# Layer norms moved ahead by one tile and fused in a macaron block (feed-forward, Mamba-2, MLP, feed-forward)

## The edit

Four things are done. In both feed-forward stages and the MLP the layer norm of the next tile is issued between the hidden layer and the second product of the tile before it, into a second set of buffers; the matmul outputs rotate over four PSUM banks instead of two (also in the Mamba stage's two projections), and the MLP's residual tiles are loaded two tiles ahead, on two semaphores, after the last addition of a tile. In the Mamba stage the two layer norms in a row are computed from one pass of statistics (the second's deviation follows from the variance of the first). The weight streams wait for the cast of the piece that they read, beside the casts' order in the queue. Three memsets clear the arenas at the start.

```diff
--- before.py
+++ after.py
@@ -202,7 +203,7 @@
     NA16 = 38912
-    NA32 = 6400
+    NA32 = 6912
     A16 = al("arena16", [128, NA16], F16)
@@ -286,9 +288,14 @@
     B.E("v", lambda e: e.tensor_scalar(P("hb2", 8), P("b2", 8), 0.5, None, ALU.mult), inc=s_v)
+    B.E("v", lambda e: e.memset(A16[:, 0:CAST_OFF], 0.0), inc=s_v)
+    B.E("v", lambda e: e.memset(A16[:, CAST_OFF + 8192:NA16], 0.0), inc=s_v)
+    B.E("v", lambda e: e.memset(A32[:, :], 0.0), inc=s_v)
+    B.dr("v")
     B.E("v", lambda e: e.memset(zer32[:, :], 0.0), inc=s_v)
...
     B.E("v", lambda e: e.memset(oneb[:, :], 1.0), inc=s_v)
+    B.E("v", lambda e: e.memset(eps2b[:, :], EPS * EPS), inc=s_v)
     B.E("v", lambda e: e.memset(zer16[:, :], 0.0), inc=s_v)
@@ -338,14 +345,22 @@
     cache_ready = {}
+    cache_marks = {k: [] for k in cache}
     for i, (key, o, w) in enumerate(cast_jobs):
...
         gd(caststg[sl][:, 0:w], wsrc[key][:, o:o + w], waits=gwait, inc=g_cast[sl])
-        yd(cache[key][:, o:o + w], caststg[sl][:, 0:w],
-           waits=[(g_cast[sl], g_cast[sl].n)], inc=y_wb[sl])
+        dv = yd(cache[key][:, o:o + w], caststg[sl][:, 0:w],
+                waits=[(g_cast[sl], g_cast[sl].n)], inc=y_wb[sl])
+        cache_marks[key].append((o + w, y_wb[sl], dv))
         cache_ready[key] = ((y_wb[0], y_wb[0].n), (y_wb[1], y_wb[1].n))
     CASTS_DONE = ((y_wb[0], y_wb[0].n), (y_wb[1], y_wb[1].n))
+
+    def cache_wait(key, off, w):
+        for end, ctr, val in cache_marks[key]:
+            if end >= off + w:
+                return [(ctr, val)]
+        raise AssertionError("no cache mark")
 
@@ -372,6 +388,7 @@
                     waits += list(self.first_waits)
+                waits += cache_wait(self.key, off, w)
                 if self.cons[sl] is not None:
@@ -398,7 +415,10 @@
 
-    def emit_ln(src_fn, out_fn, nch, w, aff=None, b_sum=4, b_sq=5, src_ready=None):
+    LNr12 = A32[:, LN_BASE - 512:LN_BASE]
+
+    def emit_ln(src_fn, out_fn, nch, w, aff=None, b_sum=4, b_sq=5, src_ready=None,
+                out_guard=None, also_ln2=None):
         nd = float(nch * 128)
@@ -431,19 +451,34 @@
         sv = B.E("s", lambda e: e.activation(LNrstd[:, 0:w], LNrstd[:, 0:w], AF.Exp, scale=-0.5), inc=s_s)
+        if also_ln2 is not None:
+            sv2b = B.E("s", lambda e: e.activation(LNr12[:, 0:w], LNvar[:, 0:w], AF.Ln,
+                                                   scale=1.0 + EPS, bias=eps2b[:, 0:1]),
+                       waits=[(s_v, vv)], inc=s_s)
+            B.dr("s")
+            sv2b = B.E("s", lambda e: e.activation(LNr12[:, 0:w], LNr12[:, 0:w], AF.Exp, scale=-0.5), inc=s_s)
+            B.W("v", [(s_s, sv2b)])
         B.W("v", [(s_s, sv)])
...
         for c in range(nch):
-            B.E("v", lambda e, c=c: e.tensor_tensor(LNmsq[:, 0:w], src_fn(c), LNm[:, 0:w], ALU.subtract), inc=s_v)
+            og = [out_guard] if (out_guard is not None and c == 0) else []
+            B.E("v", lambda e, c=c: e.tensor_tensor(LNmsq[:, 0:w], src_fn(c), LNm[:, 0:w], ALU.subtract),
+                waits=og, inc=s_v)
             B.dr("v")
...
                 wn, bn = aff
-                B.E("v", lambda e: e.tensor_tensor(LNmsq[:, 0:w], LNmsq[:, 0:w], LNrstd[:, 0:w], ALU.mult), inc=s_v)
+                B.E("v", lambda e: e.tensor_tensor(LNvar[:, 0:w], LNmsq[:, 0:w], LNrstd[:, 0:w], ALU.mult), inc=s_v)
                 B.dr("v")
                 last = B.E("v", lambda e, c=c, wn=wn, bn=bn: e.tensor_scalar(
-                    out_fn(c), LNmsq[:, 0:w], Pc(wn, c), Pc(bn, c), ALU.mult, ALU.add), inc=s_v)
+                    out_fn(c), LNvar[:, 0:w], Pc(wn, c), Pc(bn, c), ALU.mult, ALU.add), inc=s_v)
+            if also_ln2 is not None:
+                out2_fn, wn2, bn2 = also_ln2
+                B.E("v", lambda e, c=c: e.tensor_tensor(LNvar[:, 0:w], LNmsq[:, 0:w], LNr12[:, 0:w], ALU.mult), inc=s_v)
+                B.dr("v")
+                last = B.E("v", lambda e, c=c, out2_fn=out2_fn, wn2=wn2, bn2=bn2: e.tensor_scalar(
+                    out2_fn(c), LNvar[:, 0:w], Pc(wn2, c), Pc(bn2, c), ALU.mult, ALU.add), inc=s_v)
             B.dr("v")
@@ -452,11 +487,14 @@
         a16 = Bump(CAST_OFF if not final else SQ_BASE)
-        a32 = Bump(LN_BASE, base=256)
-        xln = []
-        for _ in range(NC8):
-            o = a16.take(TT)
-            xln.append(A16[:, o:o + TT])
+        a32 = Bump(LN_BASE - 512, base=256)
+        xln2 = []
+        for _ in range(2):
+            xln = []
+            for _ in range(NC8):
+                o = a16.take(TT)
+                xln.append(A16[:, o:o + TT])
+            xln2.append(xln)
         act = []
@@ -473,25 +511,33 @@
 
-        st1 = Stream(wk8, y_k8, key1, list(cache_ready[key1]) + [(s_t, s_t.n)])
-        st2 = Stream(wk32, y_k32, key2, list(cache_ready[key2]) + [(s_t, s_t.n)])
+        st1 = Stream(wk8, y_k8, key1, [(s_t, s_t.n)])
+        st2 = Stream(wk32, y_k32, key2, [(s_t, s_t.n)])
         q_cons = {0: 0, 1: 0}
...
         B.W("s", [(g_init, GI0), (y_c, YC0)])
+        vln = {}
+        hid_end = {}
+        if "nopipe" not in DBG_SKIP:
+            emit_ln(lambda c: x_sl(c, 0), lambda c: xln2[0][c], NC8, TT)
+            vln[0] = s_v.n
         for tt in range(NTT):
+            xln = xln2[tt % 2]
+            if "nopipe" in DBG_SKIP:
+                emit_ln(lambda c, tt=tt: x_sl(c, tt), lambda c, tt=tt: xln2[tt % 2][c],
+                        NC8, TT, out_guard=(s_t, hid_end.get(tt - 1, 0)))
+                vln[tt] = s_v.n
             for gi in range(16):
                 st1.queue(gi * 2048, 2048)
-            emit_ln(lambda c, tt=tt: x_sl(c, tt), lambda c: xln[c], NC8, TT)
-            vln = s_v.n
             for fc in range(NC32):
...
                 boff = (fc % 2) * 1024
-                bank = fc % 2
+                bank = fc % 4
                 for kc in range(8):
...
                     if kc == 0:
-                        w0 = [(sem, dv), (s_v, vln)]
+                        w0 = [(sem, dv), (s_v, vln[tt])]
                     t_mm(bank, ps[bank][:, 0:TT],
@@ -513,19 +559,24 @@
                 vv2 = B.E("v", lambda e, fc=fc: e.scalar_tensor_tensor(
-                    v1, c1p[fc % 2], Pc("Bc", fc), v1, ALU.mult, ALU.add), inc=s_v)
+                    v1, c1p[fc % 2], Pc("Bc", fc), v1, ALU.mult, ALU.mult if False else ALU.add), inc=s_v)
                 q_cons[fc % 2] = vv2
...
             vact = s_v.n
+            hid_end[tt] = s_t.n
+            if tt + 1 < NTT and "nopipe" not in DBG_SKIP:
+                emit_ln(lambda c, tt=tt: x_sl(c, tt + 1), lambda c, tt=tt: xln2[(tt + 1) % 2][c],
+                        NC8, TT, out_guard=(s_t, hid_end.get(tt - 1, 0)))
+                vln[tt + 1] = s_v.n
             for hdc in range(16):
...
             for dc in range(NC8):
-                bank = 2 + dc % 2
+                bank = dc % 4
                 for kc in range(32):
@@ -616,8 +667,8 @@
 
-        stip = Stream(wk8, y_k8, "ip", list(cache_ready["ip"]) + [(s_t, s_t.n)])
-        stop_ = Stream(wk32, y_k32, "op", list(cache_ready["op"]) + [(s_t, s_t.n)])
+        stip = Stream(wk8, y_k8, "ip", [(s_t, s_t.n)])
+        stop_ = Stream(wk32, y_k32, "op", [(s_t, s_t.n)])
         B.W("t", [(s_v, s_v.n), (s_s, s_s.n), (g_init, GI0), (y_c, YC0)] + list(CASTS_DONE))
@@ -631,10 +682,8 @@
                 B.W("v", [(y_vw, y_vw.n)])
-            lu = emit_ln(lambda c, sc=sc: x_sl(c, sc), lambda c: u[:, c * TT:(c + 1) * TT], NC8, TT)
-            emit_ln(lambda c: u[:, c * TT:(c + 1) * TT],
-                    lambda c: uln[:, c * TT:(c + 1) * TT], NC8, TT, aff=("ln1w", "ln1b"),
-                    src_ready=(s_v, lu))
+            emit_ln(lambda c, sc=sc: x_sl(c, sc), lambda c: u[:, c * TT:(c + 1) * TT],
+                    NC8, TT, also_ln2=(lambda c: uln[:, c * TT:(c + 1) * TT], "ln1w", "ln1b"))
             vuln = s_v.n
@@ -1018,42 +1067,50 @@
             o = a16.take(NC8 * TT); vt.append(A16[:, o:o + NC8 * TT])
-        o = a16.take(NC8 * TT); h2 = A16[:, o:o + NC8 * TT]
+        h2b = []
+        for _ in range(2):
+            o = a16.take(NC8 * TT); h2b.append(A16[:, o:o + NC8 * TT])
         act = []
...
             act.append(A16[:, o:o + TT])
-        a32 = Bump(LN_BASE, base=256)
+        a32 = Bump(LN_BASE - 512, base=256)
         o = a32.take(TT); ev = A32[:, o:o + TT]
 
-        st1 = Stream(wk8, y_k8, "m1", cache_ready["m1"])
-        st2 = Stream(wk32, y_k32, "m2", cache_ready["m2"])
+        st1 = Stream(wk8, y_k8, "m1", [(s_t, s_t.n)])
+        st2 = Stream(wk32, y_k32, "m2", [(s_t, s_t.n)])
         vb_r = vbuf.rearrange("p (c t) -> p c t", c=NC8)
...
         vt_cons = {0: None, 1: None}
+        vsem = [y_vr, y_vr2]
+        vload = {}
+        for tt in range(2):
+            w0 = [(y_vw, vwall)]
+            vload[tt] = (vsem[tt % 2], yd(vt[tt % 2].rearrange("p (c t) -> p c t", c=NC8),
+                         vb_r[:, :, tt * TT:(tt + 1) * TT], waits=w0, inc=vsem[tt % 2]))
+        B.W("v", [vload[0]])
```

(46 more changed lines are left out.)

## What the kernel has to compute

```python
x = x + 0.5 * ffn(layernorm(x))
x = x + attn(layernorm(x))
x = x + 0.5 * ffn(layernorm(x))        # same weights as the first

def ffn(x):                            # x (16, 2048, 1024), W1 (1024, 4096), W2 (4096, 1024)
    hidden = x @ W1 + b1
    q = hidden + 0.1 * (cos(th) * wr + sin(th) * wi) * wi * sin(th + 0.1 * hidden)
    return relu(q) @ W2 + b2

def attn(x):                           # width 1024
    x = x + mamba2(layernorm(x) * ln1_w + ln1_b)   # in-projection, conv, scan, gate, out-projection
    h = layernorm(x) * ln2_w + ln2_b
    return x + gelu(h @ mlp_w1.T + mlp_b1) @ mlp_w2.T + mlp_b2
```

## The kernel as it stood

| | |
|---|---|
| time, two runs | 9428.98 and 9628.38 us |
| time of the profiled execution | 9420.59 us |
| span of the profiled execution, slowest core | 9419.1 us |
| cores, shortest to longest span | 9396.5 to 9419.1 us |
| PE matmul busy | 5198.6 us (55%) |
| DVE busy | 4520.9 us (48%) |
| ACT busy | 1946.4 us (21%) |
| mean granted TensorE clock of the span | 0.71 |
| chain that ended last | PE 41%, DVE 36%, issue 12%, DMA 5%, ACT 4% |
| stages, start to end | feed-forward 527 to 1832, Mamba to 6940, MLP to 8090, feed-forward to 9419 us |
| memset of 8,192 16-bit elements a partition (L625) | 6.89 us |

### Profiler output for the unedited kernel

How to read it: one execution, slowest core, us unless ns; L and a number is a source line. 1 busy time by engine, 2 the same in 40 slices (tenths; PEclk the granted TensorE clock), 3 DMA queues, 4 the chain that set the end, 5 groups by cost and what they waited for, 6 DMA issues and landing times.

```text
span 9419.1 us, 101881 instructions; the slowest of 8 cores (9396.5 to 9419.1 us)
## 1 busy us (share of the span) xinstructions
PE 5198.6 (55%) x23072; PEld 2268.7 (24%) x23072; DVE 4520.9 (48%) x12355; ACT 1946.4 (21%) x3956; POOL 30.4 (0%) x61
## 2 busy tenths in 40 slices
PE   0057778644534444445345344444467877877777
PEld 0023323222212222212122121212123333333333
DVE  0036464556466465564564654655632222446464
ACT  0023232221211211211212112112111121223232
POOL 0000000000000000000000000000000000000000
PEclk6589999865755755656557556556578988989999
DMA  9943333210200200101002001001024433333434
GB/s 185 200 133 105 108 98 117 75 37 1 62 1 1 62 1 23 40 1 41 22 1 62 1 6 57 1 23 40 1 68 121 142 115 119 117 116 112 125 116 119
DMA packets 183291, 652.64 MB, mean 69 GB/s; under 512 B 20400, under 2 KB 37040, under 8 KB 170416
## 3 DMA queue, kind: packets, MB, share of 16 engines
q1 hardware_dynamic: 174624, 590.46, 20.5%
q0 software_dynamic: 8112, 55.66, 4.0%
HBM read 629.62 MB, written 72.09 MB: 74 GB/s over the span
## 4 chain that ended last, share of the span: by engine, by line
PE 41%; DVE 36%; issue 12%; DMA 5%; ACT 4%; DVEq 2%; another core or an unknown queue 1%; SPq 0%; ACTq 0%; POOLq 0%
PE ps L239 40%; DVE arena L510 4%; DVE arena L515 4%; DVE arena L701 3%; DVE arena L519 3%; DVE arena L896 2%; DVE arena L437 2%; DVE arena L878 2%; DVE arena L863 2%; DVEq L92 2%; DVE arena L887 2%; DVE arena L870 2%; DVE arena L968 1%; DVE arena L440 1%; DVE arena L443 1%
## 5 line engine op out<-in xcount | busy, mean ns | idle before, releaser
L239 PE MATMUL ps<-arena,wk 128*128 128x512 f16 x15552 | 3560.6, 388 | 1413.2 <-DMA wk<-cffn 444.6
L239 PEld LDWEIGHTS ps<-arena,wk 128*128 128x128 f16 x15552 | 1506.1, 99 | 3462.5 <-issue 1819.9
L239 PE MATMUL ps<-arena 128*64 128x128 f16 (+1 forms) x1568 | 454.8, 290 | 1521.5 <-DVE arena L896 1148.1
L923 ACT ACTIVATE arena<-arena 128x128 f32<-128x128 f32 x1024 | 316.9, 309 | 2417.4 <-DVE arena L860 2379.9
L860 DVE TENSOR_SCALAR arena<-ps,arena 128x128 f32<-128x128 f32 x1024 | 359.2, 351 | 783.8 <-PE ps L239 726.6
L510 DVE SCALAR_TENSOR_TENSOR arena<-arena,prm,ps 128x512 f32<-128x512 f32 x512 | 382.4, 747 | 620.2 <-ACT arena L508 531.7
L239 PEld LDWEIGHTS ps<-arena 128*64 128x64 f16 (+1 forms) x1568 | 198.3, 126 | 1785.5 <-issue 1729.7
L239 PE MATMUL ps<-arena,ind 32*128 32x128 f16 x3072 | 485.6, 292 | 67.1 <-DVE arena L863 13.9
L239 PE MATMUL ps<-arena,ones 128*128 128x128 f16 (+1 forms) x960 | 293.5, 346 | 378.5 <-DVE arena L440 142.4
L505 ACT ACTIVATE arena<-ps,prm 128x512 f32<-128x512 f32 x512 | 351.8, 687 | 547.6 <-PE ps L239 535.9
L545 DVE TENSOR_SCALAR arena<-ps,prm 128x512 f32<-128x512 f32 x128 | 96.1, 751 | 749.9 <-PE ps L239 749.9
(11 more groups left out here) (109 smaller groups left out, 3661.5 us busy)
## 6 DMA issues: line engine op xcount, KB each, us to landing
wk<-cffn SPq DMA_DIRECT2D x512, 512.0 KB, 4.2
wk<-cm SPq DMA_DIRECT2D x256, 512.0 KB, 3.9
wk<-cip SPq DMA_DIRECT2D x136, 512.0 KB, 3.9
wk<-cop SPq DMA_DIRECT2D x64, 512.0 KB, 3.9
arena<-wffn POOLq DMA_DIRECT2D x16, 1024.0 KB, 15.2
cffn<-arena SPq DMA_DIRECT2D x16, 1024.0 KB, 6.8
arena<-wm POOLq DMA_DIRECT2D x16, 1024.0 KB, 13.2
cm<-arena SPq DMA_DIRECT2D x16, 1024.0 KB, 5.6
```

Of the source, the lines that this page charges most:

```text
L239: e.matmul(a, l, r, start=st, stop=sp, tile_position=tp),
L923: sD[s] = B.E("s", lambda e, s=s: e.activation(Dex[s % 2], e1[s % 2], AF.Exp), waits=w0, inc=s_s)
```

## Timing with the edit

Faster: a run takes 5.5% less time than it did.

The changed kernel takes 9094.6 us, median of 11 runs (8925.86 to 9184.76), the kernel before beside it 9611.37 us, median of 10 (9428.98 to 9656.92). The ratio is 0.945, 95% interval 0.9418 to 0.9481: faster. The medians fell by 517 us, the lowest times by 503.

The account below looks back on a forecast made before the run. It took TensorE's idle time at the seams between 512-token tiles as the cost to remove; gains of 147, 91, 110 and 130 us sum to 478 us, from 9429 us. It predicted 8950 us, range 8860 to 9080 us.

Parts of the forecast that it names:

- the base of the sum: Whole kernel: the forecast gains, 478 us, were taken off a time before the change of 9429 us.
- first feed-forward stage, 7 seams: Seams between 512-token tiles: norm moved under the second product, 21 us times 7 seams, 147 us gained.
- last feed-forward stage, 7 seams: Last stage's seams: 13 us times 7, 91 us gained, after 8 us of stall behind the output write.
- MLP, 7 seams: Seams about 30 us long; squares (6 us) stay, weight queue blocked about 9 us on six: 110 us gained.
- Mamba, 8 tiles: From first statistics pass to in-projection, 47 us become a chain of about 31: 16 us times 8, 130 us.
- memsets at the start: Kernel start: the arena memsets, some 32 us, hide behind the casts.
- A feed-forward seam: First feed-forward stage: a seam loses 23 us; about 3 us of squares stay, one or two come back: 21 us.
- The weights behind the output write: Last stage: next tile's first weights stand behind the output write in the same queue, 8 us of stall.
- The next tile's weights behind the load of the residual tile in the MLP: MLP seams: the residual tile's prefetch blocks the weight queue, about 9 us on six of seven seams.
- The fused norm: Mamba stage, first statistics pass to in-projection: 47 us become one chain of about 31 us, 16 us times 8.
- Four banks bring nothing there, they are needed so that TensorE can run on.: Feed-forward hidden phase: VectorE sets the pace, four banks gain nothing; they let TensorE run while VectorE normalises the next tile.
- The other side, a clock that falls in denser stages: Denser stages lose granted clock 0.92; at 0.8 time stays near 9400 us; within 2% 0.04, slower by over 2% 0.01.

## Afterwards

### Why the prediction was right in its causes and wrong in its time

**The main cause.** TensorE no longer waits for the layer norm between tiles of 512 tokens; it had stood idle for 16.61 us at a feed-forward seam and for 21.85 us at one of the MLP. With the norm put back at the start of its tile, and all else of the change left, the kernel took 9278.33 us; with the norm one tile ahead it took 8925.86: 352 of 503 us. The Mamba stage's two norms, computed from one pass of statistics, are the rest: alone they took the kernel from 9425.25 to 9277.67 us, 148 us. Each of these times is the lowest of its kernel's executions; the stage lengths agree with them.

**The step that failed: the base of the sum.** The prediction took 478 us off 9429 us and gave 8950 us, range 8860 to 9080. 9429 was the lower of two times of the kernel before, the other being 9628; measured more often, its median is 9611. Taken off that, the same 478 us give 9133 us, beside a measured median of 9095. The sum of the gains was near (492 us by the stages), the level that it was taken off was not, and the range was drawn as if every run were like the lowest one: the lowest times of the changed kernel, 8925.86 to 8934.24 us, lie at the forecast, its median does not. That the sum came within 14 us is in part luck: the four terms were off by 17, 5, -23 and 15 us.

**The terms.**

| term | forecast | measured |
|---|---|---|
| first feed-forward stage, 7 seams | 147 | 164 |
| last feed-forward stage, 7 seams | 91 | 96 |
| MLP, 7 seams | 110 | 87 |
| Mamba, 8 tiles | 130 | 145 |
| memsets at the start | 0 | 0, within the spread of the cores |
| sum | 478 | 492 |

*A feed-forward seam, said to be worth 21 us, is worth 23.4.* The forecast was 23 us of norm, less about 3 us of squares that stay exposed, and one or two more for a hidden phase that starts on a warm clock. The clock part came as said: from VectorE's emptying of the product's last bank to its first hidden operation 29.0 us passed before and 4.4 pass now, 24.6 us less. The mis-sized term is the squares: TensorE started the second product 0.14 us after VectorE's last hidden operation before and 1.86 us after it now, so they cost 1.7 us and not 3, as the statistics run while VectorE still drains hidden chunks. That makes 22.9 of the 23.4 us; the last half microsecond was not taken apart. The second product itself does not start warmer: its first stretch is at the lower clock level in both kernels (granted 0.57 in the 4 us around its start before, 0.50 in the 4 us around it now), since the wait for the squares, 3.96 us, has taken the place of one of 4.29 us.

*The weights behind the output write, put at 8 us a seam in the last stage.* The trace has 8.1 us of waiting a seam. With the weights issued ahead of the writes the last stage fell from 1213 to 1144 us, 9.8 us a seam, as the matmuls became shorter too.

*The next tile's weights behind the load of the residual tile in the MLP, put at 9 us.* This is the term that was too small, and it explains the MLP's shortfall. With the weights issued ahead of the load the MLP fell by 78 us (1072 to 994 on the traced cores), 13 us for each of six seams; 4 us too little, six times, is 24 us, and 23 were missing. The load is issued only after VectorE's last addition, and the weights, issued 0.67 us behind it, came in 8.8 us after their issue, where the median is 3.7 us. The Trainium skill, page "DMA: Bandwidth & Descriptors", section "Queues, rings and completion order", has a queue's descriptors on each DMA engine taken in ring order; that agrees, the weights stood behind the residual tile's megabyte.

*The fused norm.* Forecast 16 us a tile, measured 17 to 18. The seam shown shrank from 53.4 to 36.9 us, 16.5, and was one of the longer ones: the others take 35.4 to 37.9 us, and the eight together account for 139 of 140 us on the two cores compared. The four banks of the stage's projections have no part in it, since alone they left the stage at 5134 us.

*"Four banks bring nothing there, they are needed so that TensorE can run on."* Both halves hold. Put alone into the kernel before they changed no stage by more than 1 us. Taken from the changed kernel they gave back 132 us, because the first bank of the second product is emptied only when VectorE has finished the norm: TensorE waited 8.73 us for it at an MLP seam. In the hidden phase four banks also have a cost, which the forecast left out: TensorE runs ahead, waits 3.96 us for the squares and goes on at the lower clock level; with two banks it waited 0.46 us and went on at the higher. What that costs was not measured by itself.

*The other side, a clock that falls in denser stages,* did not happen: granted were 0.97 and 0.94, where the stages before had 0.92 and 0.91, and the median time fell as much as the lowest. Part of the rise is only that waits at the lower level are gone from the mean; the matmuls of the first stage themselves went from 235 to 230 ns each, some 17 us in all. In the kernel before, the matmul weight loads right after the idle 16.61 us start 0.43 us apart, and in the second product of the changed kernel 94 matmuls take 20.45 us, 0.22 us each. The Trainium skill, page "TensorE: Matmul & The Clock Gate", section "Wait — 56ns, not 53.3ns?", gives 426.7 ns from start to start for 512 columns at 1.2 GHz and 215.7 ns at 2.4 GHz, which agrees.

### What to carry to other kernels

A short serial chain between tiles (statistics, root, normalise) belongs into the shadow of the product of the tile before. It costs a second set of buffers, and as many PSUM banks as the product fills while the normalising engine is away (a bank was filled in 6.9 us here; four were enough, two were not, three were not tried). Extra banks without the move showed nothing; the move without them gave 132 of its 352 us back. When such a chain goes, look next at what it had hidden: here a DMA that waits for the tile's end stood in the queue ahead of the next tile's first weights in each of two stages, 147 us together. And take the level of a forecast from the median of the times, not from the lowest.

### What the runs showed of the hardware

The mean granted clock of a stage is not a measure of how busy TensorE is. With two banks in the changed kernel the first stage had 0.99 and took 1041 us with TensorE busy for 892; with four it had 0.97 and took 1015 us with TensorE busy for 889. What tells is what stands ahead of a stretch at the lower level: single waits of 3.60, 3.96, 4.29 and 16.61 us had one behind them, the many waits of 0.48 us in a hidden phase (granted 1.00) had none.

A removed wait can pay more than its length: with the weights ahead in the queue the matmuls of the MLP and the last stage waited 110 us less in all and took 35 us less themselves, together 145 of the 147 us.

A DMA whose wait is not met holds back the loads behind it in its queue: the first weights of the next tile were issued 0.67 us behind the residual tile's load, which waited for VectorE's last addition, and TensorE stood idle for 11.98 us.
